# A recommendation tower in fp32 on one core: results leave in four pieces of 128 bytes, and TensorE multiplies into an unread bank in the pauses of the last tile

## The chip, the core and the metric

The kernel runs on one core of a Trainium2 chip. The metric is the device time of one execution in microseconds (us). Five engines work side by side and meet at semaphores: TensorE (PE, the matrix array), VectorE (DVE), ScalarE (ACT), GpSimd (POOL) and SyncE (SP), which only issues transfers here. Transfers run on 16 DMA engines.

## The reference

For 512 samples, 26 embedding rows of 64 numbers are looked up, projected, normalised, mixed over the 26 tables into 32 vectors, normalised again, and multiplied pairwise (with one dense vector) into 528 products. A 528x512 product and a layer norm follow, then a two-layer network whose last product gives one number for each sample. All of it is fp32.

```python
x = layer_norm(dense_t @ Wd.T, gd, bd)
y = layer_norm(jnp.einsum('bnd,ed->bne', sparse_t, Ws), gs, bs)
y = layer_norm(jnp.einsum('bne,pn->bep', y, Wsi), gsi, bsi)
T = jnp.concatenate([x[:, None, :], jnp.swapaxes(y, 1, 2)], axis=1)
Zflat = jnp.einsum('bnd,bmd->bnm', T, T)[:, TRIL_I, TRIL_J]
z = layer_norm(Zflat @ Wl.T, gl, bl) * mask
h = jnp.concatenate([z, r_dense_t], axis=1)
h = jnp.maximum(h @ W_top1 + b_top1, 0.0)
h = jnp.maximum(h @ W_top2 + b_top2, 0.0)
y = h @ W_top3          # (512, 1)
```

## The kernel before

The 512 samples are 4 tiles of 128 (`TILES`), each tile 4 blocks of 32 samples (`BLOCKS`), so there are 16 blocks. POOL gathers the embedding rows from HBM with 104 indirect DMAs, issued one after the other in block order. Everything else is a software pipeline of 21 periods written out by hand: in period `p`, each engine's loop at the end of its function does the first steps of block `p`, the later steps of block `p - 1`, and, once in four periods, steps of a whole tile that was completed earlier.

For a block: `turn` transposes the gathered rows, `gram_rows` and DVE find each row's variance, `spread_rows` mixes the normalised rows over the tables, `project` (L408) applies the embedding weights, DVE normalises the result into `terms` (L885), and `pair` (L421) multiplies each sample's 33 vectors with one another: 64 small instructions. ACT copies those products out of PSUM to `pairs` (L656).

For a tile, 5 to 8 periods after its first block began: DVE turns `pairs` into `feats` in 32x32 squares (L897), `turn_feats` (L440) transposes these on TensorE, part 0 in period `p - 5` and part 1 in period `p - 6`; ACT copies them (L682); `wide` (L453) does the 528x512 product in five chunks into the bank `wide_ps`, chunks 0, 1 and 2 in one period, 3 and 4 in the next. DVE takes mean and variance (L902 to L912), ACT normalises (`z_n`, L639), `turn_z` (L468) transposes, ACT scales (`z_t`, L689), `layer1` (L480) and `layer2` (L491, L497) follow. At last `outputs` on DVE (L933) multiplies each row of the second layer by the last weights and sums it, which leaves 128 results, one in each of the 128 partitions, in column `t` of `y`. SP then stores that column: 128 elements of 4 bytes, from 128 partitions to 512 adjacent bytes of HBM (L266). SP waits for all four stores at the end (this wait has the line L92).

For the last tile the periods 16 to 20 have no further block to work on, so its steps stand alone on a chain: each engine waits for the one before it. In period 18 `keep_clock` (L461) issues two products of the identity with a 128x512 slice of weights into `gram_ps`, which nobody reads any more, after the last chunk of `wide` and ahead of `turn_z`.

An fp32 product is two matmul instructions in the trace, each with a weight load of its own (PEld); a transpose is one.

```python
for t in range(TILES):
    sp.wait_ge(s_y, t + 1)
    sp.dma_start(out[:, t * P:(t + 1) * P].rearrange("o p -> p o"), y[:, t:t + 1]).then_inc(s_out, 16)
sp.wait_ge(s_out, 16 * TILES)
```

Of the kernel before, what the change touches and what calls it, by code (L numbers as in the profile page):

```python
# [13 lines left out]
P = 128  # L14
BATCH = 512
TILES = BATCH // P
# [22 lines left out]
SX_AT = 108  # L39
ONE_AT = 109  # L40
SUM_CHUNKS = (0, CHUNKS - 1)
CLOCK_PRODUCTS = 2


def new_gathers(j):
# [45 lines left out]
def build(nc, table, ids, dense, consts, vecs, bs_rows, wd_t, ws2, wsi_rep, wl_t, w1_t, w2_t, top_rep, out):  # L91
    with ExitStack() as ctx:  # L92
        def sb(name, shape, dt=F32):
            return ctx.enter_context(nc.sbuf_tensor(name, shape, dt))

        def sem(name):
# [77 lines left out]
        h1_t = sb("h1_t", [P, H1 // P, P])  # L174
        top = sb("top", [P, 2, H2])
        h2_w = sb("h2_w", [P, H2])
        y = sb("y", [P, TILES])


        s_ids, s_con, s_vec, s_ws, s_wsi, s_bs, s_dense, s_wd, s_wl, s_w1z, s_w2, s_out = map(sem, (  # L180
# [23 lines left out]
        s_feats, s_ft_ps, s_ft, s_wide, s_z_stats, s_z_mv, s_z_std, s_z_rstd, s_z_shift, s_z_n, s_zt_ps, s_z_t = map(sem, (  # L204
            "s_feats", "s_ft_ps", "s_ft", "s_wide", "s_z_stats", "s_z_mv", "s_z_std", "s_z_rstd", "s_z_shift", "s_z_n", "s_zt_ps",
            "s_z_t"))
        s_top, s_h1_ps, s_h1, s_h2_ps, s_y = map(sem, ("s_top", "s_h1_ps", "s_h1", "s_h2_ps", "s_y"))

        def c(name):
            a, b = CON[name]  # L210
# [24 lines left out]
        @block.sync  # L235
        def _(sp):
            sp.dma_start(ids_raw[:], ids).then_inc(s_ids, 16)
            sp.dma_start(ws_sb[:], ws2).then_inc(s_ws, 16)
            sp.dma_start(con[:, 0:2 * P], consts[:, 0:2 * P]).then_inc(s_ident, 16)
            sp.dma_start(vec[:], vecs).then_inc(s_vec, 16)  # L240
            sp.dma_start(wsi_raw[:], wsi_rep.rearrange("i p c -> p i c")).then_inc(s_wsi, 16)
            sp.dma_start(con[:, 2 * P:], consts[:, 2 * P:]).then_inc(s_con, 16)
            for t in range(TILES):
                sp.dma_start(dense_sb[:, t, :], dense[t]).then_inc(s_dense, 16)
            sp.dma_start(wd[:], wd_t.rearrange("(k p) e -> p k e", p=P)).then_inc(s_wd, 16)
            for h in range(HALVES):
                b = slice((1 - h) * D, (2 - h) * D)
                sp.dma_start(proj_w[b, h, :], bs_rows).then_inc(s_bs, 16)
            for k in range(DK):
                sp.dma_start(w1[:, ZK + k, :], w1_t[DIMS + k * P:DIMS + (k + 1) * P, :]).then_inc(s_w1d, 16)  # L250
                sp.wait_ge(s_w1d, 16 * (k + 1))
            for k in range(CHUNKS):
                sp.dma_start(wl[:, k, :], wl_t[k * P:(k + 1) * P, :]).then_inc(s_wl, 16)
                sp.wait_ge(s_wl, 16 * (k + 1))
            for k in range(ZK):
                sp.dma_start(w1[:, k, :], w1_t[k * P:(k + 1) * P, :]).then_inc(s_w1z, 16)
                sp.wait_ge(s_w1z, 16 * (k + 1))
            for k in range(H1 // P):
                sp.dma_start(w2[:, k, :], w2_t[k * P:(k + 1) * P, :]).then_inc(s_w2, 16)
                sp.wait_ge(s_w2, 16 * (k + 1))  # L260

            sp.dma_start(top[:], top_rep).then_inc(s_top, 16)

            for t in range(TILES):
                sp.wait_ge(s_y, t + 1)
                sp.dma_start(out[:, t * P:(t + 1) * P].rearrange("o p -> p o"), y[:, t:t + 1]).then_inc(s_out, 16)  # L266
            sp.wait_ge(s_out, 16 * TILES)

        @block.gpsimd
        def _(pool):  # L270
# [4 lines left out]
            pool.memset(packed[:, :, 1, ONE_AT:ONE_AT + 1], 1.0).then_inc(s_zeroed, 1)  # L275
            pool.memset(packed[:, :, 1, ONE_AT + 1:P], 0.0).then_inc(s_zeroed, 1)
            pool.memset(aux_w[:], 0.0).then_inc(s_zeroed, 1)

            pool.wait_ge(s_idx, 1)
            for t in range(TILES):  # L280
# [10 lines left out]
        def _(pe):  # L291
# [6 lines left out]
            pe.wait_ge(s_ws_cg, 1)  # L298
            pe.transpose(proj_ps[0][:, 0:P], ws_cg[:], ident).then_inc(s_proj_ps, 1)

            pe.wait_ge(s_zeroed, 7)
            pe.wait_ge(s_wsi_c, 1)
            pe.matmul(pair_ps[:, 0:PROJ], ones[0:NT, :], wsi_c0[0:NT, :], start=True, stop=True)\
              .then_inc(s_shift_ps, 1)
# [149 lines left out]
                    if k == CHUNKS - 1:  # L454
                        last.then_inc(s_wide, 1)

            def keep_clock():

                pe.wait_ge(s_prod, BLOCKS_ALL)
                for _ in range(CLOCK_PRODUCTS):  # L460
                    pe.matmul(gram_ps[:], ident, wl[:, 0, :], start=True, stop=True)  # L461

            def turn_z(t):

# [35 lines left out]
            for p in PERIODS:  # L500
# [5 lines left out]
                    gram_rows(g)  # L506
                for t in tiles(p - 5):
                    turn_feats(t, 0)
                for t in tiles(p - 6):
                    turn_feats(t, 1)  # L510
                for t in tiles(p - 7):
                    turn_z(t)
                for g in blocks(p - 1):
                    project(g, 1)
                if p == 0:
# [11 lines left out]
                for t in tiles(p - 6):  # L527
                    wide(t, (3, 4))
                    if t == TILES - 1:
                        keep_clock()  # L530
                for t in tiles(p - 7):
                    layer1(t, (0, 1))
                for t in tiles(p - 8):
# [6 lines left out]
                for t in tiles(p - 7):  # L540
                    layer1(t, (2,))
                for g in blocks(p - 1):
                    pair(g)

        @block.scalar
        def _(act):

            act.wait_ge(s_zeroed, 7)
            act.activation(x_std[:, 0:1], eps[:], ACT.Sqrt).then_inc(s_warm, 1)

            act.wait_ge(s_ws_ps, 1)
# [197 lines left out]
        def _(dve):  # L749
# [43 lines left out]
            def pair_weights():  # L793
# [8 lines left out]
                dve.wait_ge(s_pair_v, 3)  # L802
                a, b = VEC["gi"]
                dve.tensor_tensor(gij[:], vec[:, a:b], gj[:], ALU.mult).then_inc(s_pair_v, 1)
                dve.wait_ge(s_zeroed, 7)
                for k in range(CHUNKS):
                    pick_i = c("pick_i")[:, k * PROJ:(k + 1) * PROJ]
                    pick_j = c("pick_j")[:, k * PROJ:(k + 1) * PROJ]
# [117 lines left out]
            def outputs(t):  # L926

                dve.wait_ge(s_h2_ps, t + 1)
                if t == 0:
                    dve.wait_ge(s_top, 16)  # L930
                else:
                    dve.wait_ge(s_y, t)
                dve.scalar_tensor_tensor(h2_w[:], wide_ps[:, 0:H2], 0.0, top[:, 1, :], ALU.max, ALU.mult,  # L933
                                         accum_out=y[:, t:t + 1]).then_inc(s_y, 1)

            for p in PERIODS:
                for t in tiles(p - 7):
# [116 lines left out]
```

## Time and profile before

| | us |
|---|---|
| median of 3 executions | 188.44 |
| lowest and highest | 186.51, 188.93 |
| the profiled execution, its own time | 188.37 |
| its span in the trace | 186.6 |
| TensorE busy | 153.2 (82%) |
| VectorE busy | 104.8 (56%) |
| ScalarE busy | 96.3 (52%) |
| GpSimd busy | 101.7 (55%) |

The span runs from the first to the last thing that the trace shows; 1.77 us of the execution's own time lie outside it. A row of the trace names an engine, a line of the code, an operation, and its output and inputs by the program's names; a PSUM bank is called `bank` whatever its use. "Idle before" is how long the engine had waited, and for whom. The granted clock of TensorE (PEclk) is given as a share of its full 2.4 GHz; 0.50 is 1.2 GHz. The ends of matmuls are modelled, so an instruction's duration is longer than its distance to the next one.

### The profile page before, as it was taken

Reading aid. Unit: us, or ns where it says so; the run is one execution under the profiler, and the core shown is the slowest. Engines: PE = TensorE matmul, PEld = TensorE weight load, DVE = VectorE, ACT = ScalarE, POOL = GpSimd, SP = SyncE. Lnnn points to the kernel's source line nnn. Section 1 sums busy time; section 2 is a strip of 40 time slices with the busy share of each in tenths; the row PEclk is TensorE's granted clock in tenths of the full one; section 3 lists DMA queues with packets and bytes.
Section 4 is the critical chain, followed back from the end, with each engine's and each line's share of the span. In section 5 each row is a group of like instructions: output and inputs, shape, how many; then the busy total and the mean of one; then the engine's idle time right before and its main releaser. Section 6 shows DMA issues by size and latency. Waiting matters only on the chain.

```text
span 186.6 us, 4323 instructions
## 1 busy us (share of the span) xinstructions
PE 153.2 (82%) x1653; PEld 99.6 (53%) x1653; DVE 104.8 (56%) x263; ACT 96.3 (52%) x242; POOL 101.7 (55%) x115
## 2 busy tenths in 40 slices
PE   1497699998889998899899898999999895797910
PEld 1385466464646465686655477674547663332800
DVE  0758846727696747757692957578475936202100
ACT  3373536646856765856556485746557572203200
POOL 6777877777787777777787777787600000000000
PEclk9999979999999999999999999999999999579996
DMA  4943445433111111111363111117400000000000
GB/s 95 245 141 135 100 130 134 114 87 108 28 32 28 25 28 31 25 28 29 23 27 34 26 28 31 24 29 23 26 11 0 7 0 4 0 0 0 0 0 0
DMA packets 9492, 8.56 MB, mean 46 GB/s; under 512 B 4480, under 2 KB 6400, under 8 KB 9472
## 3 DMA queue, kind: packets, MB, share of 16 engines
q0 software_dynamic: 3328, 3.41, 14.5%
q1 hardware_dynamic: 6144, 4.88, 9.4%
q8 instruction: 13, 0.21, 0.5%
q14 instruction: 7, 0.06, 0.1%
HBM read 8.28 MB, written 0.00 MB: 44 GB/s over the span
## 4 chain that ended last, share of the span: by engine, by line
PE 45%; DVE 16%; ACT 13%; issue 12%; POOL 7%; DMA 3%; ACTq 0%; DVEq 0%
PE bank L408 9%; POOL emb L285 7%; PE bank L421 6%; PE bank L393 6%; PE bank L453 5%; PE bank L378 5%; PE bank L480 5%; ACT sq L647 5%; DVE var_p L866 4%; DVE terms L885 3%; PE bank L367 2%; PE bank L354 2%; DVE emb_n L856 2%; DVE prod L834 2%; ACT spr L614 2%
## 5 line engine op out<-in xcount | busy, mean ns | idle before, releaser
L285 POOL DMA_INDIRECT emb<-in_table,idx x104 | 100.0, 962 | 32.4 <-issue 31.4
L866 DVE TENSOR_REDUCE var_p<-sq 128x16 f32<-128x512 f32 x32 | 21.8, 682 | 33.7 <-ACT sq L647 33.5
L408 PE MATMUL bank<-spr,proj_w 128*128 128x512 f32 x64 | 33.6, 610 | 0.0
L614 ACT COPY spr<-bank 64x512 f32<-64x512 f32 x32 | 18.6, 581 | 23.1 <-PE bank L393 21.8
L647 ACT ACTIVATE sq<-bank 128x512 f32<-128x512 f32 x32 | 19.1, 597 | 14.5 <-PE bank L408 14.5
L393 PEld LDWEIGHTS bank<-spread,emb_n 128*128 128x128 f32 x128 | 19.1, 190 | 13.7 <-DVE emb_n L856 13.2
L393 PE MATMUL bank<-spread,emb_n 128*128 128x192 f32 (+4 forms) x128 | 21.3, 310 | 4.6 <-DVE emb_n L856 4.6
L453 PE MATMUL bank<-wl_g,feats_t 128*128 128x512 f32 x40 | 21.9, 671 | 1.0 <-ACT feats_t L682 1.0
L885 DVE TENSOR_TENSOR terms<-bank,rstd_p 128x512 f32<-128x512 f32 x32 | 20.6, 685 | 0.5
L378 PEld LDWEIGHTS bank<-gram,emb_t 128*128 128x128 f32 x104 | 13.6, 199 | 13.3 <-ACT emb_t L605 12.8
L378 PE MATMUL bank<-gram,emb_t 128*128 128x128 f32 x104 | 16.3, 297 | 1.5 <-ACT emb_t L605 1.5
L421 PE MATMUL bank<-terms 128*32 128x33 f32 x1024 | 12.9, 198 | 3.8 <-DVE terms L885 3.8
L421 PEld LDWEIGHTS bank<-terms 128*32 128x32 f32 x1024 | 10.8, 109 | 8.6 <-DVE terms L885 7.9
L480 PE MATMUL bank<-z_t,w 128*128 128x128 f32 x96 | 12.8, 279 | 3.2 <-ACT z_t L689 3.2
L480 PEld LDWEIGHTS bank<-z_t,w 128*128 128x128 f32 x96 | 11.5, 191 | 5.7 <-ACT z_t L689 3.1
L656 ACT COPY pairs<-bank 128x264 f32<-128x264 f32 x16 | 9.8, 611 | 7.9 <-PE bank L421 7.6
L453 PEld LDWEIGHTS bank<-wl_g,feats_t 128*128 128x128 f32 x40 | 7.8, 210 | 10.1 <-issue 5.4
L367 PE MATMUL bank<-con,emb 128*128 128x128 f32 x52 | 9.4, 294 | 1.9 <-DMA emb<-in_table,idx 1.9
L408 PEld LDWEIGHTS bank<-spr,proj_w 128*128 128x128 f32 x64 | 10.1, 198 | 0.5 <-issue 0.5
L856 DVE TENSOR_TENSOR emb_n<-emb,rstd_e 128x384 f32<-128x384 f32 (+1 forms) x16 | 9.5, 591 | 0.6
L843 DVE TENSOR_REDUCE var_e<-prod 128x6 f32<-128x384 f32 (+1 forms) x16 | 9.4, 586 | 0.5
L834 DVE TENSOR_TENSOR prod<-bank,emb 128x384 f32<-128x384 f32 (+1 forms) x16 | 9.3, 582 | 0.3 <-PE bank L378 0.3
(105 smaller groups left out, 170.3 us busy)
## 6 DMA issues: line engine op xcount, KB each, us to landing
emb<-in_table,idx POOLq DMA_INDIRECT x104, 2.8
w<-in_w_t SPq DMA_DIRECT2D x5, 256.0 KB, 2.7
wl<-in_wl_t SPq DMA_DIRECT2D x5, 256.0 KB, 2.6
dense_sb<-in_dense SPq DMA_DIRECT2D x4, 128.0 KB, 3.0
w<-in_w_t SPq DMA_DIRECT2D x4, 128.0 KB, 2.2
top<-in_top_rep SPq DMA_DIRECT2D x1, 256.0 KB, 2.7
wsi_raw<-in_wsi_rep SPq DMA_DIRECT2D x1, 208.0 KB, 3.7
con<-in_consts SPq DMA_DIRECT2D x1, 205.5 KB, 3.8
```

The source lines that it names most:

```text
L285: pool.indirect_dma_start(emb[:, t, i, h * D:(h + 1) * D], None, table, bass.IndirectOffsetOnAxis(ap=idx[:, at:at + 1], axis=0),).then_inc ...
L378: last = pe.matmul(gram_ps[:, n * P:(n + 1) * P], emb_t[:, g % 2, n * P:(n + 1) * P], gram[:], start=True, stop=True)
L393: last = pe.matmul(spread_ps[:, lo * PROJ:(lo + n) * PROJ], emb_n[:, t % 2, i, :], spread[:, SPREAD_AT[k]:SPREAD_AT[k + 1], :], start=(k = ...
L408: pe.matmul(proj_ps[h][:], proj_w[:, h, :], spr[:, g % 2, h, :], start=True, stop=True)\
L421: last = pe.matmul(pair_ps[PROJ * q:PROJ * (q + 1), b * ZC:(b + 1) * ZC], terms[:, g % 2, m, 2:SLOTS], terms[:, g % 2, m, 0:ZC], start=Tru ...
L453: last = pe.matmul(wide_ps[:], feats_t[:, k, :], wl_g[:, k, :], start=(k == 0), stop=(k == CHUNKS - 1))
L480: last = pe.matmul(hid_ps[:, m * P:(m + 1) * P], w1[:, k, m * P:(m + 1) * P], z_t[:, k, :], start=(k == 0 and m == 0), stop=(k == ZK - 1), ...
L614: act.copy(spr[a, g % 2, h, :], spread_ps[a, :]).then_inc(s_spr, 1)
L647: act.activation(sq[:, h * BS:(h + 1) * BS, :], proj_ps[h][:].rearrange("e (b p) -> e b p", p=PROJ), ACT.Square).then_inc(s_sq, 1)
L856: dve.tensor_tensor(emb_n[:, t % 2, rows[0]:rows[0] + w, :].rearrange("p i (h d) -> p (i h) d", d=D), e.rearrange("p i (h d) -> p (i h) d" ...
L866: dve.tensor_reduce(var_p[:, a], sq[:, a, :], AX.X, ALU.add).then_inc(s_var_p, 1)
L885: dve.tensor_tensor(terms[:, g % 2, a, 2:SLOTS], proj_ps[h][:].rearrange("e (b p) -> e b p", p=PROJ), rstd_p[:, a].unsqueeze(2).to_broadca ...
```

## The change

Two things are changed.

The results: `y` becomes 128 x 4 x 32 (for each tile a square of 32 columns, of which column 0 holds the results), cleared once by POOL. After `outputs` has written the 128 results of a tile, DVE waits for its own write and transposes the square in 32x32 pieces into `y_t`. There the results of partitions 0 to 31 stand side by side in partition 0, those of 32 to 63 in partition 32, and so on. SP stores from the partitions 0, 32, 64 and 96, four pieces of 32 adjacent elements (128 bytes).

The unread products: `keep_clock` gets a list of widths and is called at five places of the last tile instead of one, with products of 128x512 and 128x256: before and after the last `pair`, after `turn_feats` part 0, after `wide` (2.5 products where there were two), and after `turn_z`.

```diff
-CLOCK_PRODUCTS = 2
...
-        y = sb("y", [P, TILES])
+        y = sb("y", [P, TILES, 32])
+        y_t = sb("y_t", [P, TILES, 32])
...
             for t in range(TILES):
-                sp.wait_ge(s_y, t + 1)
-                sp.dma_start(out[:, t * P:(t + 1) * P].rearrange("o p -> p o"), y[:, t:t + 1]).then_inc(s_out, 16)
+                sp.wait_ge(s_y_t, t + 1)
+                sp.dma_start(out[:, t * P:(t + 1) * P].rearrange("o (q b) -> (o q) b", b=32), y_t[::32, t, :])\
+                  .then_inc(s_out, 16)
...
             pool.memset(aux_w[:], 0.0).then_inc(s_zeroed, 1)
+            pool.memset(y[:], 0.0).then_inc(s_zeroed, 1)
...
-            def keep_clock():
+            def keep_clock(columns):
 
                 pe.wait_ge(s_prod, BLOCKS_ALL)
-                for _ in range(CLOCK_PRODUCTS):
-                    pe.matmul(gram_ps[:], ident, wl[:, 0, :], start=True, stop=True)
+                for n in columns:
+                    pe.matmul(gram_ps[:, 0:n], ident, wl[:, 0, 0:n], start=True, stop=True)
...
                 for t in tiles(p - 5):
                     turn_feats(t, 0)
+                    if t == TILES - 1:
+                        keep_clock((256,))
...
                 for t in tiles(p - 7):
                     turn_z(t)
+                    if t == TILES - 1:
+                        keep_clock((256,))
...
                 for t in tiles(p - 6):
                     wide(t, (3, 4))
                     if t == TILES - 1:
-                        keep_clock()
+                        keep_clock((512, 512, 256))
...
                 for g in blocks(p - 1):
+                    if g == BLOCKS_ALL - 1:
+                        keep_clock((512, 512))
                     pair(g)
+                    if g == BLOCKS_ALL - 1:
+                        keep_clock((512, 256))
...
                 dve.scalar_tensor_tensor(h2_w[:], wide_ps[:, 0:H2], 0.0, top[:, 1, :], ALU.max, ALU.mult,
-                                         accum_out=y[:, t:t + 1]).then_inc(s_y, 1)
+                                         accum_out=y[:, t, 0:1]).then_inc(s_y, 1)
+                dve.wait_ge(s_y, t + 1)
+                dve.transpose(y_t[:, t, :], y[:, t, :]).then_inc(s_y_t, 1)
```

The three waits for `s_zeroed` (on PE, ACT and DVE) go from 7 to 8.

On TensorE, from the second layer of the third tile to the end of the program, the order before (`pair` is the row of `terms` into bank7, `wide` the rows of `wl_g`, the unread products those into bank1):

```order
L497 MATMUL bank5<-w2,h1_t 128x256 x4
L421 MATMUL bank7<-terms 32x33 x32
L440 MATMUL bank6<-con,feats 128x128 x3
L453 MATMUL bank5<-wl_g,feats_t 128x512 x3
L440 MATMUL bank6<-con,packed 128x128 x2
L453 MATMUL bank5<-wl_g,feats_t 128x512 x2
L461 MATMUL bank1<-wl,con 128x512 x2
L468 MATMUL bank0<-con,z_n 128x128 x3
L480 MATMUL bank6<-z_t,w1 128x128 x12
```

And the same place of the changed kernel (its lines stand two further down):

```order
L499 MATMUL bank5<-w2,h1_t 128x256 x4
L463 MATMUL bank1<-wl,con 128x512 x2
L423 MATMUL bank7<-terms 32x33 x32
L463 MATMUL bank1<-wl,con 128x512
L463 MATMUL bank1<-wl,con 128x256
L442 MATMUL bank6<-con,feats 128x128 x3
L463 MATMUL bank1<-wl,con 128x256
L455 MATMUL bank5<-wl_g,feats_t 128x512 x3
L442 MATMUL bank6<-con,packed 128x128 x2
L455 MATMUL bank5<-wl_g,feats_t 128x512 x2
L463 MATMUL bank1<-wl,con 128x512 x2
L463 MATMUL bank1<-wl,con 128x256
```

The real products stand in the order they had; unread ones now stand ahead of `pair`, behind it, and behind each of the two transposes. The second order goes on with the transposes of `z_n`, one unread product of 128x256, and `layer1`.

On SyncE, the stores of the results (the first figure is the number of pieces, the second the elements in each):

```order
-L266 DMA out_y<-y 128x1 x4
+L266 DMA out_y<-y_t 4x32 x4
```

There are four stores as before, one for each tile, and nothing else moves on that engine.

## Rows read from the trace of the kernel before

**Rows 1.** The page: TensorE's busy time, and its granted clock in 40 slices.
```profile
PE 153.2 (82%) x1653; PEld 99.6 (53%) x1653; DVE 104.8 (56%) x263; ACT 96.3 (52%) x242; POOL 101.7 (55%) x115
...
PEclk9999979999999999999999999999999999579996
```

**Rows 2.** Chain of work that ended last, pieces in time order: start us, us, what.
```profile
159.13 0.89 PE bank L440 x3
...
160.04 0.49 ACT feats_t L682
...
160.57 5.49 PE bank L453 x6
166.05 0.28 PE bank L440 x2
...
166.78 2.00 PE bank L453 x4
...
171.20 0.56 PE bank L468 x3
...
172.39 2.93 PE bank L480 x24
...
176.09 2.01 PE bank L497 x8
```

**Rows 3.** Three stretches: length, each engine's busy time (instructions), granted clock, DMA share, GB/s.
```profile
34.00:155.00 121.00, 111.74 (x1365) 72.52 (x1364) 79.90 (x179) 74.40 (x188) 76.64 (x80) 1.00 0.23 31
155.00:159.00 4.00, 1.42 (x68) 0.88 (x66) 2.53 (x8) 0.90 (x2) 0.00 (x0) 1.00 0.04 4
159.00:166.00 7.00, 6.30 (x10) 2.70 (x11) 0.83 (x2) 1.32 (x8) 0.00 (x0) 0.51 0.00 0
```

**Rows 4.** Timeline of TensorE: start us, us, work [idle before, ended by].
```profile
24.75 1.47 PE L378 MATMUL bank<-gram,emb_t 128*128 128x128 f32 x6
...
92.44 0.94 PE L378 MATMUL bank<-gram,emb_t 128*128 128x128 f32 x6 [0.22 <-ACT emb_t L605]
...
153.66 1.99 PE L497 MATMUL bank<-w,h_t 128*128 128x256 f32 x8
157.06 0.77 PE L421 MATMUL bank<-terms 128*32 128x33 f32 x64 [1.40 <-DVE terms L885]
...
168.60 1.88 PE L461 MATMUL bank<-wl,con 128*128 128x512 f32 x4
```

**Rows 5.** Line L461: durations in ns (least, median, most), first and last start.
```profile
L461 PE MATMUL bank<-wl,con x4: 592/592/592, 168.6 to 169.9; 128*128 128x512 f32 x4
```

**Rows 6.** SyncE: the last store's issue, and the wait behind it (us, times, longest).
```profile
178.58 0.33 SPq L266 DMA_DIRECT2D out_y<-y  x1
...
SPq L92 <- DMA out_y<-y: 7.3, 1, 7.3
```

**Rows 7.** Transfers: packets after 178 us; then loads with KB and us to landing.
```profile
q1 hardware_dynamic: 144, 0.00, 0.9%
...
ids_raw<-in_ids SPq DMA_DIRECT2D x1, 104.0 KB, 2.0
...
proj_w<-in_bs_rows SPq DMA_DIRECT2D x2, 32.0 KB, 3.2
...
vec<-in_vecs SPq DMA_DIRECT2D x1, 16.5 KB, 2.2
```

**Rows 8.** VectorE: two groups (durations in ns), and the last tile's turn of the pairs.
```profile
L897 DVE STREAM_TRANSPOSE feats<-pairs x8: 578/707/836, 58.2 to 159.0; 128x384 f32<-128x384 f32 x4, 128x672 f32<-128x672 f32 x4
...
L876 DVE COPY terms<-x_t x16: 183/190/273, 29.3 to 154.9; 128x32 f32<-128x32 f32 x16
...
158.50 1.34 DVE L897 STREAM_TRANSPOSE feats<-pairs 128x384 f32<-128x384 f32 x2 [1.15 <-ACT pairs L656]
```

**Rows 9.** Timeline of GpSimd at the start of the program.
```profile
1.62 0.63 POOL L277 MEMSET aux_w<- 128x640 f32 x1
3.30 1.09 POOL L285 DMA_INDIRECT emb<-in_table,idx  x1 [1.05 <-DVE idx L752]
```

More of the change, by code:

```diff
@@ L206, in build @@
             "s_z_t"))
-        s_top, s_h1_ps, s_h1, s_h2_ps, s_y = map(sem, ("s_top", "s_h1_ps", "s_h1", "s_h2_ps", "s_y"))
+        s_top, s_h1_ps, s_h1, s_h2_ps, s_y, s_y_t = map(sem, ("s_top", "s_h1_ps", "s_h1", "s_h2_ps", "s_y", "s_y_t"))
         def c(name):
@@ L299, in _ @@
             pe.transpose(proj_ps[0][:, 0:P], ws_cg[:], ident).then_inc(s_proj_ps, 1)
-            pe.wait_ge(s_zeroed, 7)
+            pe.wait_ge(s_zeroed, 8)
             pe.wait_ge(s_wsi_c, 1)
@@ L542, in _ @@
                 for g in blocks(p - 1):
+                    if g == BLOCKS_ALL - 1:
+                        keep_clock((512, 512))
                     pair(g)
+                    if g == BLOCKS_ALL - 1:
+                        keep_clock((512, 256))
         @block.scalar
         def _(act):
-            act.wait_ge(s_zeroed, 7)
+            act.wait_ge(s_zeroed, 8)
             act.activation(x_std[:, 0:1], eps[:], ACT.Sqrt).then_inc(s_warm, 1)
@@ L804, in pair_weights @@
                 dve.tensor_tensor(gij[:], vec[:, a:b], gj[:], ALU.mult).then_inc(s_pair_v, 1)
-                dve.wait_ge(s_zeroed, 7)
+                dve.wait_ge(s_zeroed, 8)
                 for k in range(CHUNKS):
```

## The prediction

> **What bounds the kernel now.** I read the page first: TensorE is the busiest engine with 82% of the span, and its granted clock is near full in all slices but a few: one early in the program, two about five slices from the end, and the last [rows 1]. The stretches say more. From 34 to 155 us TensorE works 111.74 of 121 us at a clock of 1.00 (2.4 GHz). The change leaves this part nearly alone, so it keeps its length. From 155 to 159 us TensorE works only 1.42 us of 4, and right behind it, from 159 to 166, the clock is 0.51, which is the lower of its two levels, 1.2 GHz, nearly all the time [rows 3].
>
> The chain of work shows what that costs, since the last tile stands on it alone. Six instructions of `wide` take 5.49 us where four of the same kind, 6 us later, take 2.00; three transposes take 0.89 where three others take 0.56 [rows 2]. Last I read SyncE's waits: the final store is issued at 178.58, its issue takes 0.33, and SP then waits 7.3 us for it [rows 6]. So landing takes 7.6 us from the start of the issue, for 512 bytes, with no engine at work beside it. Nothing else in the tail is that long. The end of the span is 186.6, so some 0.4 us follow the landing.
>
> **The change part by part.** The sum starts from the profiled execution's own 188.37 us (span 186.6 and 1.77 around it); it lies 0.07 from the median of 188.44, so the sum can stand for the median.
>
> *The clock in the last tile.* Before `pair` and behind it TensorE pauses: `pair` starts at 157.06 after 1.40 us of idleness [rows 4], and the transposes start at 159.13 [rows 2], 1.3 us after it ends. The unread products fill both pauses. TensorE would then work through from 153 to 160 us much as it does from 34 to 155, where the clock never fell [rows 3]. I take it that the clock stays at 2.4 GHz. Then:
> - `turn_feats` part 0: 0.89 becomes the 0.56 of three like transposes [rows 2], −0.33.
> - `wide` chunks 0 to 2: two instructions more than the 2.00 us of four [rows 2]. One 128x512 instruction is 0.43 apart from the next: four end after 1.88, one lasts 0.59, and (1.88 − 0.59) / 3 = 0.43 [rows 4, 5]. So 2.00 + 0.86 = 2.86 instead of 5.49, −2.63.
> - `turn_feats` part 1, 0.28 on the chain, two instructions: −0.1 at most; I take 0.08.
>
> Together −3.04. If the clock falls just as before, it is 0. If it falls halfway through that stretch, it is 1.5. More than 3.04 is excluded by the clock of 1.00 before and behind.
>
> *What the unread products cost where they stand.* TensorE takes its instructions in order, so each of them can hold up the real one behind it. At full clock:
> - Ahead of `pair`, two products, four instructions: 1.72 us. The eight of L497 start at 153.66 and are 0.23 apart, so TensorE is free at 155.50; the fill ends at 157.22 and `pair` starts at about 157.25 instead of 157.06 [rows 4]. Queued behind `pair` are ACT's copy, DVE's turn and everything after: +0.19. Bounds: 0, if the modelled ends lie late, and 0.4.
> - Behind `pair`: `pair` takes 0.77 [rows 4], then come 2 x 0.43 + 2 x 0.23 = 1.32, to 159.34 at the latest; the transposes could start at 159.13 + 0.19 = 159.32. Hidden, with nothing to spare.
> - Behind `turn_feats` part 0, a product of 256 columns: 0.46 beside ACT's copy of 0.49 [rows 2]; both begin behind the transposes, and ACT's result takes another 0.04 to reach `wide`: about 0.1 to spare.
> - Behind `wide`: 2.18 us from about 168.60 (in the old clock time), against `turn_z` at 171.20 [rows 2, 4]: 0.4 to spare.
> - Behind `turn_z`: 0.46 between 171.76 and 172.39, when `layer1` starts [rows 2]: hidden, 0.2 to spare.
>
> In these four places the cost is nothing while the clock is up; at 1.2 GHz each fill doubles and that cover is gone (below).
>
> *The store.* Before, one store is 128 pieces of 4 bytes; the trace counts 144 packets after 178 us, 128 and one more for each of 16 engines [rows 7]. Now it has 4 pieces of 128 bytes. No small store of few pieces is in this trace, so the price is bounded. From above: 7.6 us as now [rows 6], no gain; more is excluded, because the bytes and the destination are the same and the pieces fewer. From below: the quickest transfer of all, `ids_raw`, 2.0 us from issue to landing. The nearest in its pieces is `vec`, 16.5 KB over 128 partitions, or 132 bytes in each, 2.2 us; `proj_w`, small too but behind others, took 3.2 [rows 7]. I take 2.2, as `vec` has pieces of nearly this size. These are loads and this is a store, so I keep both ends. 7.63 − 2.2 = −5.43.
>
> The Trainium skill ("DMA: Bandwidth & Descriptors", section "Specifications") speaks against part of this: it says that a transfer wants pieces of at least 512 bytes, and that below that the DMA engine reads, modifies and writes. By that rule 128-byte pieces are still slow ones, only fewer. Were the 5.6 us above 2.0 spent by eight pieces on each of 16 engines in turn, one piece would cost 0.7, the landing 2.7, and the sum would be 0.5 higher.
>
> *DVE's turn of the results.* One transpose of 128x32 on the path to the last store. From the two forms of L897, 578 ns for 384 columns and 836 for 672 [rows 8], a column costs 0.9 ns and the start 234, so 32 columns cost 263 ns. A copy of 128x32 takes 190 [rows 8]. I take 0.26, and 0.02 for the semaphore: +0.28, between 0.2 and 0.4. For tile 2 the transpose ends near 157.6, and DVE's next work starts at 158.50 after idling 1.15 us [rows 8]; in the tiles 0 and 1 it stands at the same place of the period. Nothing. The three earlier stores end long before the program does.
>
> *The clearing of `y`.* One memset more on POOL, less than the 0.63 of `aux_w`, at about 2.2 us; POOL's first gather only starts at 3.30 after waiting 1.05 us for the indices [rows 9]. Hidden. If it weren't, 0.2.
>
> Sum: 188.37 − 3.04 + 0.19 + 0.28 − 5.43 = 180.37, rounded to 180.4.
>
> **The rivals.**
>
> *A. The clock falls all the same.* The unread products do not keep it up, or it falls at another moment. For it: an early slice, where TensorE has work, also shows a clock of only 0.7 [rows 1]. Against it: it fell behind the emptiest 4 us of the pipeline, and stood for 121 us where TensorE was 92% busy [rows 3]. Then the −3.04 goes, the fill behind `turn_feats` doubles to 0.92 and costs 0.16: 188.37 + 0.19 + 0.16 + 0.28 − 5.43 = 183.6.
>
> *B. The store takes as long as before.* The 7.6 us are a cost of this store's way to HBM and not of its 128 pieces. For it: the packets are few and their time is 0.9% of the engines' [rows 7], so the pieces themselves are not seen to be slow. Against it: 104 KB land in 2.0 us. Then 180.37 + 5.43 = 185.8. If each piece costs much, but not all, and landing takes 4 to 5 us, the result is 182.2 to 183.2.
>
> The Trainium skill (the same page, section "Anatomy of one DMA") puts the fixed cost of a transfer at about 2.0 us, most of it the wait until the last byte is confirmed in the target, and says that it scales with nothing. By that rule alone 512 bytes would land in 2.0 us before the change too. The trace has 7.6, so the rule leaves 5.6 unexplained, and what they depend on is not known from it.
>
> *C. Slower: the fills at half clock stand in the way.* Place: the stretch from 155.5 to 176 us. If the clock is at 1.2 GHz from its start, the four instructions ahead of `pair` take 3.44 and not 1.72, so `pair` starts 1.9 us late. Behind the start of `pair` 0.77 + 2.64 stand against the 2.07 that pass until the transposes (+1.3). Behind `turn_feats` +0.2. `wide` chunks 3 and 4 go from 2.00 to 3.66, two thirds of 5.49 (+1.7); the fill behind them takes 4.36 where 2.5 are free (+1.8). `turn_z` and its fill +0.7. `layer1`, by L378's 1.47 against 0.94 for six instructions [rows 4], goes from 2.93 to some 4.6 (+1.6), `layer2` from 2.01 to 3.7 (+1.7). Together +10.9: 188.37 + 10.9 + 0.28 − 5.43 = 194.1, slower by 3%. It decides for "slower" from 8.9 us of such delay on. For it: in the old kernel the fall came at this very place. Against it: the clock is 1.00 until 159 [rows 3], so the fill ahead of `pair` runs at full speed.
>
> *D. A and B together:* 188.37 + 0.19 + 0.16 + 0.28 = 189.0.
>
> **How the numbers follow.** Forecast, 180.4 with its own range of 179.2 to 182.0: 0.66. Partial gain of the store: 0.07. A: 0.14. B: 0.08. C: 0.03. D: 0.02. A measurement of this kernel tells about 2% from no change, which puts the bound at 188.44 x 0.98 = 184.7. Faster by more: forecast, partial gain and A, 0.87. Within 2%: B and D, 0.10. Slower: C, 0.03. The range starts at 179.0, the forecast with a landing of 2.0 and the spread of the runs, and ends at 184.2, above A; it leaves out B, C and D, 0.13, and some of the edges.
>
> **What would show it.** The chain of work should have the six instructions of the first part of `wide` in about 2.9 us, and the stretch between `pair` and the second part of `wide` a clock of 1.00. `pair` of the last block should start right after an unread product, some 0.2 us late. SyncE's wait behind the last store should be near 1.9 us, with 8 packets or so instead of 144. The transpose should take 0.26 us. A clock of 0.5 anywhere behind 155 us would make the first part wrong, a wait of more than 4 us the second. The distance from the first gather to the last `terms` should be that of before; if it isn't, the change reached work that I hold untouched.

## The result and the profile after

| | before | changed |
|---|---|---|
| median, us (4 executions each) | 187.66 | 178.73 |
| lowest and highest | 186.51, 188.93 | 178.33, 182.23 |
| profiled execution | 188.37 | 178.33 |
| its span | 186.6 | 176.5 |

The ratio is 0.9515 with an interval of 0.9424 to 0.9607: the change makes the kernel 4.9% faster. Run once more (changed_again below), the same kernel took 179.30 (178.32 to 180.08), ratio 0.9519 (0.9436 to 0.9602). The intervals leave out executions more than 1.5% above the fastest of their kernel, the medians don't. The forecast was 180.4 with a range from 179.0 to 184.2. The direction and most of the amount came as said; 178.73 lies 0.3 us below the range, while the 179.30 of the repeat lies inside it.

The page of the changed kernel, busy times and granted clock:

```profile
PE 152.9 (87%) x1667; PEld 99.9 (57%) x1667; DVE 105.5 (60%) x267; ACT 96.4 (55%) x242; POOL 101.6 (58%) x116
...
PEclk9999999999999999999999999999999999999999
```

Both dents in the middle of the clock's line [rows 1] are gone, the early one too, which the change doesn't touch. (The last dent of before was idle time behind the last product.)

The chain of work of the changed kernel, its lines two further down than before on TensorE and ten on ScalarE and VectorE (start us, us, what):

```profile
154.18 1.72 PE bank L463 x4
155.89 0.69 PE bank L423 x56
156.59 1.49 PE bank L463 x4
158.07 0.39 PE bank L442 x3
...
158.49 0.49 ACT feats_t L692
...
159.02 2.84 PE bank L455 x6
161.86 0.23 PE bank L442 x2
...
162.54 2.00 PE bank L455 x4
...
166.96 0.56 PE bank L470 x3
...
168.15 2.93 PE bank L482 x24
...
171.85 2.01 PE bank L499 x8
...
174.35 0.21 DVE y_t L946
```

`wide`'s first six instructions take 2.84 us and not 5.49 [rows 2]; 2.86 was forecast. `layer1` and `layer2` take 2.93 and 2.01 as before. The unread products (L463) stand on the chain around `pair`.

The timeline of TensorE in the changed kernel, where the second layer of tile 2 and the first unread products stand:

```profile
152.18 1.99 PE L499 MATMUL bank<-w,h_t 128*128 128x256 f32 x8
154.01 1.88 PE L463 MATMUL bank<-wl,con 128*128 128x512 f32 x4
155.82 0.76 PE L423 MATMUL bank<-terms 128*32 128x33 f32 x64
```

The same layer started at 153.66 before [rows 4]: the changed kernel is 1.48 us ahead of the old one before it reaches the first changed place on TensorE. The stretches of the changed kernel (length, busy time of each engine, granted clock, DMA share, GB/s):

```profile
22.00:24.00 2.00, 1.33 (x6) 0.80 (x7) 1.70 (x9) 1.53 (x3) 1.48 (x2) 1.00 0.36 81
24.00:26.00 2.00, 2.00 (x15) 1.52 (x14) 1.22 (x3) 0.96 (x2) 1.39 (x3) 1.00 0.40 117
...
155.00:159.00 4.00, 3.89 (x76) 1.97 (x74) 2.41 (x6) 1.12 (x3) 0.00 (x0) 1.00 0.02 4
159.00:166.00 7.00, 6.52 (x16) 2.97 (x17) 1.04 (x3) 1.48 (x9) 0.00 (x0) 1.00 0.00 0
```

And two of the kernel before, which show where its 1.48 us went:

```profile
22.00:24.00 2.00, 1.52 (x5) 1.00 (x6) 1.22 (x7) 1.22 (x3) 1.39 (x3) 0.67 0.65 148
24.00:26.00 2.00, 2.00 (x8) 1.48 (x7) 0.38 (x1) 0.60 (x1) 1.63 (x2) 0.50 0.44 139
```

From 22.7 to 26 us the profiled execution of before ran at 1.2 GHz with the same work in front of TensorE. Six instructions of `gram_rows` took 1.47 us there [rows 4] and 0.83 in the changed kernel, and the next work behind the slow stretch started 1.48 us apart. Before:

```profile
26.92 0.95 PE L345 MATMUL bank<-ones,x_t 128*128 128x1 f32 x8
```

Changed:

```profile
23.91 0.83 PE L380 MATMUL bank<-gram,emb_t 128*128 128x128 f32 x6
...
25.44 0.95 PE L347 MATMUL bank<-ones,x_t 128*128 128x1 f32 x8
```

From there to the second layer of tile 2 the distance stays between 1.42 and 1.48. Ahead of the fall the changed kernel was 0.19 behind (block 1's `turn` started at 22.48 before and 22.67 after), so the fall itself cost 1.67. Last, SyncE, the transfers and the added transpose of the changed kernel:

```profile
174.59 0.50 SPq L266 DMA_DIRECT2D out_y<-y_t  x1
...
SPq L91 <- DMA out_y<-y_t: 1.0, 1, 1.0
```

```profile
q1 hardware_dynamic: 8, 0.00, 0.1%
```

```profile
L946 DVE STREAM_TRANSPOSE y_t<-y x4: 211/211/213, 89.0 to 174.3; 128x32 f32<-128x32 f32 x4
```

The store lands 1.5 us after its issue began, with 8 packets; before it was 7.6 with 144 [rows 6, 7].

One more view of the kernel before shows when its 144 packets ran (length, busy times, clock, DMA share, GB/s):

```profile
179.00:180.00 1.00, 0.00 (x0) 0.00 (x0) 0.00 (x0) 0.00 (x0) 0.00 (x0) 1.00 0.08 1
180.00:181.00 1.00, 0.00 (x0) 0.00 (x0) 0.00 (x0) 0.00 (x0) 0.00 (x0) 1.00 0.00 0
```

All 144 lie between 179.4 and 179.8 us, and from there to the landing at 186.2 the trace shows no packet. So the packets took no longer than 0.4 us together, and over 6 us of the wait stand behind them. What the store waits for there, the trace doesn't say.

So the two profiled executions differ by 10.04 us: 1.48 up to the start of `layer2` of tile 2; 2.76 from there to the last `outputs` (24.46 before, 178.12 − 153.66, against 21.70 after, 173.88 − 152.18); −0.25 from there to the issue of the last store (0.46 against 0.71); 6.11 from the issue to the end of the span (8.02 against 1.91); and −0.06 outside the span.

### The profile page after: what moved, and what is told of

The parts are those of the page before. It is cut to its first block, busy times and chain, and to the rows that moved or that the text cites. A ratio compares the mean times of both kernels' runs of the same rounds, so it can differ in the third digit from the quotient of the medians.

```text
span 176.5 us, 4356 instructions
## 1 busy us (share of the span) xinstructions
PE 152.9 (87%) x1667; PEld 99.9 (57%) x1667; DVE 105.5 (60%) x267; ACT 96.4 (55%) x242; POOL 101.6 (58%) x116
## 4 chain that ended last, share of the span: by engine, by line
PE 42%; POOL 18%; issue 13%; DVE 13%; ACT 10%; DMA 3%; ACTq 0%; DVEq 0%
POOL emb L287 18%; PE bank L410 9%; PE bank L395 7%; PE bank L482 5%; PE bank L423 5%; PE bank L455 4%; PE bank L380 4%; ACT sq L657 4%; DVE var_p L876 3%; PE bank L369 2%; PE bank L499 2%; DVE emb_n L866 2%; ACT spr L624 2%; PE bank L463 2%; DMA emb<-in_table,idx 2%
## 5 line engine op out<-in xcount | busy, mean ns | idle before, releaser
L410 PE MATMUL bank<-spr,proj_w 128*128 128x512 f32 x64 | 32.7, 595 | 0.0
L455 PE MATMUL bank<-wl_g,feats_t 128*128 128x512 f32 x40 | 19.3, 600 | 0.6 <-ACT feats_t L692 0.5
L380 PEld LDWEIGHTS bank<-gram,emb_t 128*128 128x128 f32 x104 | 12.9, 191 | 12.2 <-ACT emb_t L615 12.2
L380 PE MATMUL bank<-gram,emb_t 128*128 128x128 f32 x104 | 15.5, 287 | 1.1 <-ACT emb_t L615 1.1
L423 PE MATMUL bank<-terms 128*32 128x33 f32 x1024 | 13.4, 198 | 2.5 <-DVE terms L895 2.5
L455 PEld LDWEIGHTS bank<-wl_g,feats_t 128*128 128x128 f32 x40 | 7.0, 189 | 8.6 <-issue 4.3
```

The costliest lines, as they stand in the source:

```text
L380: last = pe.matmul(gram_ps[:, n * P:(n + 1) * P], emb_t[:, g % 2, n * P:(n + 1) * P], gram[:], start=True, stop=True)
L410: pe.matmul(proj_ps[h][:], proj_w[:, h, :], spr[:, g % 2, h, :], start=True, stop=True)\
L423: last = pe.matmul(pair_ps[PROJ * q:PROJ * (q + 1), b * ZC:(b + 1) * ZC], terms[:, g % 2, m, 2:SLOTS], terms[:, g % 2, m, 0:ZC], start=Tru ...
L455: last = pe.matmul(wide_ps[:], feats_t[:, k, :], wl_g[:, k, :], start=(k == 0), stop=(k == CHUNKS - 1))
```

## The experiments

There were 17 kernels, one of them the changed one again. The first four below ran on one chip beside the old kernel, the next four on another, the two after them on a third; the old kernel's median there was 188.09, 187.78 and 187.21. The verdict was faster for the last six of these ten, the same (within 2%) for fills_only, and unclear for store_only, no_fill_at_pair and early_fill. The mean granted clock of each execution is given where it matters; a hundredth below 1.00 is some 3.6 us at 1.2 GHz (0.01 x 178 / 0.5). It counts the last microseconds of waiting for a store too, and doesn't say where in the program the clock was low.

**fills_only**: the changed kernel with the old store.

```diff
-                sp.wait_ge(s_y_t, t + 1)
-                sp.dma_start(out[:, t * P:(t + 1) * P].rearrange("o (q b) -> (o q) b", b=32), y_t[::32, t, :])\
-                  .then_inc(s_out, 16)
+                sp.wait_ge(s_y, t + 1)
+                sp.dma_start(out[:, t * P:(t + 1) * P].rearrange("o p -> p o"), y[:, t, 0:1]).then_inc(s_out, 16)
...
-                dve.wait_ge(s_y, t + 1)
-                dve.transpose(y_t[:, t, :], y[:, t, :]).then_inc(s_y_t, 1)
```

> The changed kernel with the old store: SP sends 128 pieces of 4 bytes from y and DVE's turn is gone, the unread products stay. Theory (the two parts act apart, the store's landing time hangs on its pieces): the wait behind the last store is 7.3 us again, the clock is 1.00 from 155 us on, and the time is that of the changed kernel + 6.1 (7.63 against 1.5 from issue to landing) - 0.2 for the turn, about 184.6. Rival (the store's landing depends on what else runs, or on the time of day in the program): the wait is 1 to 3 us and the time stays near 179.

Measured: 185.13 us (10 executions, 183.22 to 188.06), ratio to before 0.9882 (0.9831 to 0.9933). SyncE's wait behind the last store:

```profile
SPq L91 <- DMA out_y<-y: 7.3, 1, 7.3
```

The wait is back to the digit, and the clock is 1.00 from 155 us to the last product. The store is an item of its own. The unread products alone bring 1.2%: by the interval that is more than nothing, but less than 2%.

**store_only**: the new store, and of the unread products only the two of before.

```diff
-                        keep_clock((512, 512, 256))
+                        keep_clock((512, 512))
```

and the four other calls of `keep_clock` left out.

> The changed kernel without the new unread products: only the two of 512 columns behind the last part of wide stay, as before the change; the new store stays. Theory: the wait behind the last store is 1.0 us, and the time is that of the old kernel - 6.1 + 0.2, about 181.8 to 182.5 with the old median of 187.66 to 188.44; in the profile the clock falls to about 0.5 for some microseconds between 155 and 170. Rival (the unread products are worth nothing in most executions, because the clock stays up by itself): the same time as the changed kernel, 178.7.

Measured: 181.07 us, four executions of 182.56, 181.13, 181.02 and 178.43, mean clock 0.972, 0.990, 0.981 and 1.000. Ratio 0.9629 (0.9418 to 0.9841). The wait behind the store is 1.0, and the profiled execution has the clock at 0.50 from 160 to 165 us. One execution kept the clock up, as the rival says; of the other three only the profiled one shows where it fell, early (up to 26 us) and late, and two are below the 181.8 that the theory gave as the least. So the late fall doesn't come in every execution, and this kernel doesn't give its size, since it can fall early as well.

**no_fill_at_pair**: the changed kernel without the two calls around the last `pair`.

```diff
                 for g in blocks(p - 1):
-                    if g == BLOCKS_ALL - 1:
-                        keep_clock((512, 512))
                     pair(g)
-                    if g == BLOCKS_ALL - 1:
-                        keep_clock((512, 256))
```

> The changed kernel without the unread products ahead of and behind the last pair (3.5 of 6.5 of them), the small ones behind the two transposes and behind wide stay. Theory (the two pauses around pair are what brings the clock down): the clock falls near 159 us, wide's first six instructions take about 5.5 us instead of 2.84, and the time is 2.5 to 3 us above the changed kernel. Rival (the later ones hold it): the same time as the changed kernel, or 0.2 less, because pair starts 0.2 earlier.

(What is left out is 3.5 of 7 products of 512 columns, not of 6.5.) Measured: 179.46 us (178.71 to 181.27), mean clock 1.00, 0.99, 0.99, 0.981. In the profiled execution TensorE paused ahead of `pair` as before the change, and the clock still stayed up:

```profile
156.93 0.77 PE L423 MATMUL bank<-terms 128*32 128x33 f32 x64 [1.40 <-DVE terms L891]
159.00 0.55 PE L442 MATMUL bank<-con,feats 128*128 128x128 f32 x3 [1.30 <-DVE feats L903]
```

Inconclusive: with an early and a late fall both left to chance, four executions don't tell what the pair of calls brings. That asked for a kernel without the early fall.

**early_fill**: two unread products more, in period 0.

```diff
+            def early_fill():
+                pe.wait_ge(s_sum_row, 1)
+                pe.matmul(pair_ps[:], ident, dense_t[:, 0:2, :, :], start=True, stop=True)
...
                     spread_rows(g)
+                if p == 0:
+                    early_fill()
```

and the same call ahead of `layer1(t, (0, 1))`, which in period 0 is ahead of `spread_rows`.

> The changed kernel with two more unread products of 128x512 in period 0, ahead of and behind spread_rows, into the bank of pair that is free then. Theory (the clock of 0.50 from 22.7 to 26 us in the trace of before, 1.5 us, is a chance of each execution, and comes from TensorE's pauses near 19.5 and 21.7 us): all executions have a mean clock of 1.0 and agree within 0.5 us, none as long as the changed kernel's 182.23; the best ones stay at 178.3, or 0.1 to 0.3 above, if a product stands in the way of spread_rows. Rival (the slow execution of the changed kernel has another cause): its time scatters as that of the changed kernel.

Measured: 179.38 us (178.79 to 180.15), mean clock 0.99, 1.00, 1.00, 1.00. In the one at 0.99 the clock fell at 16.8 us, before either added product. The theory is wrong in its place: the fall came behind the pauses ahead of `turn` and `gram_rows` (0.9 and 0.7 us), which these products don't fill.

**changed_again** and **early_more**, one chip. The second has four unread products in period 0: 512 columns ahead of `turn`, 256 behind it, 512 ahead of `spread_rows` and 512 behind it.

> The changed kernel itself once more, beside its variants on one chip: 178.3 to 178.8 us for an execution whose mean clock is 1.0, about 1.6 us more for one whose clock falls once, which shows as a mean of 0.99.

> The changed kernel with four unread products in period 0: 512 columns ahead of turn, 256 ahead of gram_rows, 512 ahead of and 512 behind spread_rows. Theory (the fall of the clock between 16 and 26 us comes from TensorE's pauses from 13.8 us on, of which the kernel early_fill filled only the last two): every execution has a mean clock of 1.00 and they agree within 0.6 us, at 178.3 to 178.9. Rival (the early fall doesn't depend on these pauses): some executions at 0.99, 1 to 1.6 us longer, as in early_fill.

Measured: the changed kernel took 179.86, 178.74, 180.08 and 178.32 us, with mean clocks of 0.99, 1.00, 0.99, 1.00. early_more took 180.09, 179.95, 179.54 and 179.66 with the clock at 1.00 (once 0.999). So the early fall varies between executions, and with all four pauses filled none showed. Thirteen profiled executions, of the old kernel and of variants that leave period 0 as it is, tell how often it comes: eight fall, two of them at 16 us and six between 22 and 24 us, and five don't.

The fall is not all that varies. The two profiled executions of the changed kernel differ by 1.53 us (179.86 against 178.33). Of this 0.84 is there at the first `pair` (30.43 against 29.59), behind a fall at 16.4 us. The other 0.7 arises between the `pair` of block 3 and that of block 5, which start 16.96 us apart in one and 16.23 in the other, both at a clock of 1.00. What makes this second difference wasn't looked for.

The median of early_more is 0.5 above that of the changed kernel, and all four executions are above the 178.9 that the theory gave as the most. In the profiles its first `pair` starts 0.44 later than in the first profile (30.03 against 29.59), which can be the price of the added products, and it has the longer stretch from block 3 to 5 as well (16.97). It is no improvement; it is a cleaner ground for the late fall.

**early_more_old_late** and **early_more_no_pair**, the same with the unread products of store_only and of no_fill_at_pair in the last tile.

> As early_more, but of the unread products in the last tile only the two of before the change, so that a mean clock below 1.00 can only be the late fall. Theory: nearly every execution falls (mean clock 0.98 or 0.99) and takes 181 to 181.6 us, 2.8 more than early_more; what the changed kernel's unread products bring is that. Rival (the late fall is a chance too, as the one execution of store_only at 178.43 suggests): a part of the executions stays at 1.00 and at 178.2 to 178.5 us, 0.2 below early_more, the others are 2 to 3 us longer, so the mean gain is 1.5 to 2.5.

> As early_more, but without the unread products ahead of and behind the last pair. Theory (the pauses around pair bring the clock down): the same as early_more_old_late. Rival (any of the late products can hold it): a mean clock of 1.00 in most executions, and 178.1 to 178.6 us, 0.2 below early_more.

Measured: early_more_old_late 182.28 us (181.04 to 182.88), mean clock 0.981 three times and 0.99; early_more_no_pair 180.62 (180.50 to 182.29), mean clock 0.981 once and 0.99 four times. Two stretches of each profile (length, TensorE's busy time, clock, DMA share, GB/s), first early_more_old_late:

```profile
155.00:159.00 4.00, 1.77 (x69) 1.00 0.02 4
160.00:165.00 5.00, 4.43 (x7) 0.50 0.00 0
```

then early_more_no_pair:

```profile
155.00:159.00 4.00, 1.57 (x68) 0.93 0.02 4
160.00:165.00 5.00, 5.00 (x8) 0.50 0.00 0
```

and early_more:

```profile
155.00:159.00 4.00, 4.00 (x75) 1.00 0.02 4
160.00:165.00 5.00, 4.40 (x14) 1.00 0.00 0
```

With the early fall filled away, all nine executions of these two kernels have a mean clock below 1.00, and none of early_more has one below 0.999. The added unread products together bring 182.28 − 179.81 = 2.5 us. How this splits stays open. By the medians the two calls around `pair` bring 0.8 and the later ones 1.7; by the profiled executions (182.88, 182.29 and 180.09) it is 2.2 and 0.6. The mean clocks of the executions that weren't profiled (0.99 against mostly 0.981) suggest that the later products shorten the fall.

**fill_ahead_only** and **fill_behind_only**: early_more with only one of the two calls around `pair`.

> As early_more (179.81 us, clock 1.00), but without the unread products behind the last pair; the two ahead of it stay. TensorE's pause of about 1.2 us between pair and the transposes is back, the one ahead of pair is filled. Theory (one pause of this size is borne, as in every period of the tile before; it takes both): clock 1.00 in all executions, 179.6 to 180.1 us. Rival (either pause is enough): a mean clock of 0.98 to 0.99 and 180.5 to 182.3, as in early_more_no_pair.

> As early_more, but without the two unread products ahead of the last pair; those behind it stay. pair starts 0.2 us earlier. Theory (it takes both pauses): clock 1.00 and 179.4 to 179.9 us, 0.2 below early_more. Rival (either pause is enough): a mean clock of 0.98 to 0.99 and 180.5 to 182.3.

Measured: ahead only 178.97 us (177.58 to 179.72), mean clock 1.00 in all four (once 0.999); behind only 181.05 (179.34 to 182.04), mean clock 1.00, 1.00, 0.991, 0.991. With the products ahead alone a pause of 1.3 us behind `pair` remains and is borne. With those behind alone one of 1.4 us ahead of it remains, and half of the executions have a lower mean clock and are 2.0 to 2.7 us longer. So the products ahead of `pair` were enough in these four, where without either call all five of early_more_no_pair fell, and those behind `pair` aren't shown to be needed. None of four against two of four can be chance, so it isn't shown that the pause ahead counts for more than the one behind. Nor are 0.8 us against early_more, on another chip, a gain: at a mean clock of 1.00 the executions of fill_ahead_only alone lie 2.1 us apart.

**The stores.** Seven kernels, the changed one with another store for the last tile alone, one execution each. What they leave out of the output stands in their expectations. The edit is in each case the source and target of one `dma_start`, and where results go to a scratch tensor, the declaration of it too; for instance in store_far, store_step_64 and store_step_32:

```diff
                 sp.wait_ge(s_y_t, t + 1)
+                if t == TILES - 1:
+                    sp.dma_start(scratch[:, 0:1], y[:, t, 0:1], allow_slow_non_contiguous=True).then_inc(s_out, 16)
+                    break
```

> The changed kernel, but the last tile's store sends 64 of the 128 results, straight from y, as 64 pieces of 4 bytes to adjacent places (the other 64 are left out). Theory (each 4-byte piece costs its own time, one after the other, at the 512 bytes they share): the wait behind it is 1.0 + (7.3 - 1.0) / 2 = 4.2 us. Rival (a store from many partitions has a fixed price): 7.3. Rival (pieces of one DMA engine go in turn, 4 now where there were 8, at 0.8 each): 4.2 as well; the kernel store_far tells these two apart.

> The last tile's 128 results leave as 128 pieces of 4 bytes, but 512 bytes apart, into a scratch tensor in HBM (the last quarter of the output is left out). Theory (pieces that fall into the same few bytes of HBM wait for one another): about 1 to 2 us of wait. Rival (a 4-byte piece costs the same wherever it goes): 7.3 us.

> The last tile's store sends the whole square of y, 128 pieces of 128 bytes, 16 KB, to adjacent places of a scratch tensor (the last quarter of the output is left out). Theory (what costs is the write of less than some unit into a unit that others write too): 1 to 2 us of wait. Rival (the number of pieces decides, 0.05 us each): 7.3 us.

> The last tile's store sends 4 pieces of 4 bytes, 128 bytes apart in the output (the other 124 results of the tile are left out). Theory: no pieces share their place, so the wait is 1.0 us as with 4 pieces of 128 bytes. Rival (any piece under a certain size has a price of its own): above 1.3 us.

> The last tile's store sends 16 of the 128 results straight from y, 16 adjacent pieces of 4 bytes, 64 bytes in all (the other 112 are left out). Measured so far: 7.3 us of wait for 128 adjacent pieces, 6.2 for 64, 1.1 for 128 that lie 512 bytes apart. Theory (pieces within one unit of some 64 bytes are written one after the other, units side by side): still near 5 to 6 us. Rival (the wait grows with the number of adjacent pieces from some base): with 0.017 us for a piece, as between 64 and 128, 5.4; with nothing fixed, 0.05 us for a piece, 1.8. So a value under 3 takes down the theory, one of 5 to 6 leaves both a fixed price for adjacency and the unit.

> 128 pieces of 4 bytes, 64 bytes apart, into a scratch tensor (the last quarter of the output is left out). Theory (only pieces in the same 64 bytes wait for one another): 1.1 us as at 512 bytes. Rival (a wider unit, of 256 or 512 bytes): 4 or more.

> 128 pieces of 4 bytes, 32 bytes apart, into a scratch tensor (the last quarter of the output is left out). Theory (a unit of 64 bytes, about 0.35 us for each piece in it after the first): 1.4 to 1.5 us. Rival (a unit of 32 bytes): 1.1. Rival (a wider unit): 4 or more.

SyncE's wait in the kernel store_64_pieces:

```profile
SPq L91 <- DMA out_y<-y: 6.2, 1, 6.2
```

in store_far:

```profile
SPq L91 <- DMA scratch<-y: 1.1, 1, 1.1
```

in store_16_pieces:

```profile
SPq L91 <- DMA out_y<-y: 1.0, 1, 1.0
```

| pieces x bytes | distance of their targets | target | packets | wait, us |
|---|---|---|---|---|
| 128 x 4 (before; fills_only) | 4 bytes | output | 144 | 7.3 |
| 64 x 4 | 4 bytes | output | 80 | 6.2 |
| 16 x 4 | 4 bytes | output | 32 | 1.0 |
| 128 x 4 | 32 bytes | scratch | 144 | 1.1 |
| 128 x 4 | 64 bytes | scratch | 144 | 1.1 |
| 128 x 4 | 512 bytes | scratch | 144 | 1.1 |
| 128 x 128 | 128 bytes | scratch | 144 | 1.1 |
| 4 x 4 | 128 bytes | output | 8 | 1.0 |
| 4 x 128 (changed) | 128 bytes | output | 8 | 1.0 |

Within the output tensor the table shows that many small pieces side by side are slow and few are not. What it doesn't show is that their lying side by side is the reason. Every quick store of 128 pieces went to the scratch tensor, which is declared internal to the program, and the two stores with a long wait went to the output. So there are two readings: the long wait needs many pieces and targets side by side, or it needs many pieces and the output as their target. A store of 128 adjacent pieces into scratch, or of 128 pieces apart into the output, would decide, and neither was run. Either way neither the packets nor the 4 bytes of a piece cost by themselves: store_far has both, and waits 1.1. My theory of a unit of 64 bytes, in which pieces wait for one another, falls with store_16_pieces: its 16 pieces lie in 64 adjacent bytes and take 1.0. The packets would fit another reading: there are 16 more than pieces wherever there are at least 16 pieces, as if 16 engines shared them, one piece each in store_16_pieces, four and eight in the two with a long wait. A long wait would then come with a store in which pieces of the same engine lie side by side. That is argued from the table, and no run tried it; 6.2 for four and 7.3 for eight isn't proportional either. It stays open.

## Why the prediction was right or wrong

*Right: the clock, for most of its size.* The step gave −3.04 and +0.19 for the late start of `pair`, −2.85 in all. The profiled executions differ by 2.76 there, and the kernels without an early fall by 2.5 in the median. `pair` came later than `terms` by 0.30 (155.82 against 154.23 + 1.29) where 0.05 was the distance before, so the fill ahead of it cost 0.25 and not 0.19. The other fills cost nothing that shows, as worked out.

Less right is the mechanism in one point. I held the fall for something that comes in every execution as long as the two pauses around `pair` are there. It varies (one of four executions of store_only and the profiled one of no_fill_at_pair kept the clock), and the products ahead of `pair` alone kept it in four of four. Nor is it shown that the changed kernel never falls in its last tile: its one execution of 182.23 us at a mean clock of 0.991 was not profiled, and is as long as those in which fill_behind_only fell (182.04).

*Right: the turn and the memset.* The transpose took 0.21 (0.26 forecast); the way from `outputs` to the issue grew by 0.25 (0.28 forecast, between 0.2 and 0.4). The memset took 0.20 at 2.19 us, and the first gather started at 3.36, 0.06 later than before.

*Wrong: the size of the store's term.* The step took 2.2 us from issue to landing from `vec`, and 2.0 as the lower end. It took 1.5. Both are loads, and a load's time to land was no lower bound for this store's. The term was −6.1 and not −5.43, the largest error in a step of the sum. The mechanism (pieces) was right in direction only: the kernel store_far has 128 pieces too, into another tensor, and waits 1.1. Nor are the pieces seen to go out slowly one after the other, which was the picture behind 0.7 for each: before the change the 144 packets ran within 0.4 us, and the wait stands behind them.

The Trainium skill ("DMA: Bandwidth & Descriptors", section "Specifications") has pieces below 512 bytes read, modified and written. By size alone that doesn't tell the slow stores here from the quick ones: 4-byte pieces waited 7.3 and 6.2 us in two stores and 1.1 or 1.0 in five others, and 128-byte pieces 1.0 and 1.1. Its section "Anatomy of one DMA" puts the fixed cost at about 2.0 us for the path issued from GpSimd; the prediction didn't name this limit. This store, issued from SyncE, took 1.5 in all.

*Wrong: the start of the sum, 188.37.* The part from 34 to 155 us kept its length between these two profiles (111.91 us of work in 121 against 111.74). But I started the sum from an execution with a fall of the clock at 22.7 us, saw that dent in the page's line, used it as an argument in rival A, and didn't ask whether it would come again. It varies: the changed kernel was at a mean clock of 1.00 in five of eight executions. It was worth 1.48 us between these two profiles, and neither a term nor a rival held it; the range had 1.2 us for the spread of the runs, without saying what makes that spread. The sign I had named for untouched work did come: from the first gather to the last `terms` it was 153.71 us before (3.30 to 157.01) and 152.16 after (3.36 to 155.52). Its reading was wrong, since nearly all of the 1.55 us arise at this fall and not in work that the change reached.

These two errors account for the miss: 180.37 − 0.7 (store) − 1.5 (early fall) = 178.2, against 178.33 in the profiled execution. With the store's term right the forecast would have been 179.7, with the early fall left out 178.9. Each alone would leave the forecast above 178.73; the lower end of the range would have held with either mended.

Whether the median lies inside the range was partly luck. It hung above all on which of four executions fell: three of the first four didn't (178.73), two of the next four did (179.30, inside).

*The rivals.* A: no profile of a kernel with all the unread products shows a fall in the last tile, so it isn't the rule; in single executions it stays possible. Its 0.16 for the fill behind `turn_feats` at half clock was 0.08 in the profiles (from the first transpose to `wide` 1.55 us in early_more_no_pair, 1.47 in early_more_old_late). B is shown wrong by the wait of 1.0, which fills_only brings back to 7.3 with the old store. C is shown wrong too: the clock was at 1.00 when the fills ahead of `pair` began (and its bound for a slower kernel works out at 9.0, not 8.9). D falls with B.

## What to carry to other kernels

Look at the last store by itself: its wait is a row of SyncE, and a column of single 4-byte results stored to adjacent places cost 6 us more here than the same bytes in four pieces. Before you start a sum from one profiled execution, look along its clock line for falls that may not come again, and put their price (here 0.8 to 1.7 us) into the range; to measure one such fall, first remove the others. Unread products paid here (2.5 us) where pauses stood ahead of `wide` on the chain of the last tile; in period 0 the same remedy left the median 0.5 us higher. When a test moves a store to another place, keep its target tensor, or two causes stay mixed.

## What was not expected of the hardware

- The wait behind a store of 4-byte pieces was 7.3, 6.2 and 1.0 us for 128, 64 and 16 adjacent ones in the output, and 1.1 for 128 pieces 32 bytes or more apart in a scratch tensor. It is not proportional to their number.
- In the slow store the packets were through 1.2 us after the issue began, and 6.4 us of waiting followed in which the trace shows none.
- The issue of a store from SyncE took 0.50 us with 4 pieces from 4 partitions and with 64 from 64, 0.37 with 16 and 0.33 with 128.
- The clock falls in the first 26 us and in the last tile, in some executions and not in others, with the same pauses in TensorE's work in front.
